# Sums over states of three of eight token tiles moved from VectorE to GpSimd, ScalarE and TensorE

## The diff under test

Three tiles, one of each piece, no longer have their sums on VectorE. Their 16 states are added up in a PSUM bank of their own, `heap`, by TensorE, which turns a block and adds it to the bank in one matmul. For tile 4, GpSimd multiplies hrows by C rows that were broadcast from memory (cbc), and TensorE turns the products onto the heap; VectorE adds the heap to y once. For tiles 0 and 6, TensorE turns hrows as before, ScalarE multiplies by C on its way out of hT into SBUF (hc), and TensorE turns that back onto the heap, on top of the turned y; VectorE multiplies the heap by the gate once, straight into yT, so the turn of y and its eviction fall away, and z of these tiles is projected with channels on the partitions. The bank comes from dA, which has two instead of three.

The B rows of the first two states are spread by a matmul, and VectorE makes their four products instead of GpSimd. Ten small constants come in one load. C rows are stored to memory beside the B rows. The chain at the end is cut into steps with slots of their own. All of SLOT has new values; GpSimd's products with the gates of the second half of the tokens (`pool_mg`) move from slots 126 and later to 163 and later, and TensorE's second expert matmuls of that half (`pe_m2`) from 148 and later to 185 and later.

```diff
+DC, DS, DTR = 4, 16, 16
+PRODUCED, SCALED = (4,), (0, 6)
+HEAPED = tuple(sorted(PRODUCED + SCALED))
...
-        NDA, GROUPS, NBU, NBB, NHT = 3, 3, 3, 3, 2
+        NDA, GROUPS, NBU, NHT = 2, 3, 3, 2
+        ROWS_BY_PE = 2
         carry = sb("carry", [P, DS, G])
         hrows = sb("hrows", [P, GROUPS * G, T])
         bu = [sb(f"bu{i}", [P, 2 * T]) for i in range(NBU)]
-        bbc = [sb(f"bbc{i}", [P, T]) for i in range(NBB)]
+        bbc = [sb(f"bbc{i}", [P, T]) for i in range(2)]
+        cbc = [sb(f"cbc{i}", [P, P]) for i in range(2)]
+        hc = sb("hc", [P, DI])
         own = [sb(f"own{i}", [P, T]) for i in range(2)]
 
         hT = [ps(f"hT{i}", [P, DI]) for i in range(NHT)]
         dA = [ps(f"dA{i}", [P, T]) for i in range(NDA)]
+        heap = ps("heap", [P, DI])
...
-        TURNS = [(q, j) for q in range(NQ) for j in TILES[q // DS]]
-        TURN_AT = {G * (q + 1) + (j - EDGES[q // DS]) * G // len(TILES[q // DS]): i for i, (q, j) in enumerate(TURNS)}
+        SINGLE = tuple(tuple(j for j in t if j not in PRODUCED) for t in TILES)
+        HEAP_TILE = tuple(next((j for j in t if j in HEAPED), None) for t in TILES)
+        TURNS = [(q, j) for q in range(NQ) for j in SINGLE[q // DS]]
+        TURN_AT = {G * (q + 1) + SINGLE[q // DS].index(j) * G // len(SINGLE[q // DS]): i for i, (q, j) in enumerate(TURNS)}
+        HEAPS = [q for q in range(NQ) if HEAP_TILE[q // DS] is not None]
...
+            def spread_c(q):
+
+                k, n = divmod(q, DS)
+                i = produced(q) - 1
+                w.wait_ge(s_bdram, 16 * (k + 1))
+                w.wait_ge(s_hc, i - 1)
+                eng.dma_start(cbc[i % 2][:, :], bc_dram[DS + n:DS + n + 1, HEAP_TILE[k] * P:(HEAP_TILE[k] + 1) * P].to_broadcast([P, P])
+                              ).then_inc(s_cbc[i % 2], 16)
...
-                eng.dma_start(ident[:, :], ident_in).then_inc(s_ident, 16)
-                eng.dma_start(nega[:, :, :], alog).then_inc(s_alog, 16)
-                for dst, src in ((win_s[:, :, 0:DI], win[:, :, 0:DI]), (wconv_s[:, :, :], wconv), (bconv_s[:, :], bconv)):
-                    eng.dma_start(dst, src).then_inc(s_win, 16)
-                for dst, src in ((d_s[:, :], dvec), (wx_s[:, :, :], wx), (wdt_s[:, :], wdt), (cent_s, cent),
-                                 (wrc_s[:, :, 0:E], wroute), (mb1_s[:, :], mb1)):
+                eng.dma_start(small_s[:, :], small).then_inc(s_small, 16)
+                eng.dma_start(win_s[:, :, 0:DI], win[:, :, 0:DI]).then_inc(s_win, 16)
+                for dst, src in ((wdt_s[:, :], wdt), (cent_s, cent)):
                     eng.dma_start(dst, src).then_inc(s_wfirst, 16)
...
+            def gather(q):
+
+                k, n = divmod(q, DS)
+                j = HEAP_TILE[k]
+                w.wait_ge(s_unheap, heaps_before(j))
+                if n == 0 and j in SCALED:
+                    w.wait_ge(s_yin, j + 1)
+                    for g in range(G):
+                        pe.matmul(heap[:, g * P:(g + 1) * P], y[:, j % RING, g * P:(g + 1) * P], ident[:, :], is_transpose=True,
+                                  start=(g == 0), stop=False, skip_group_check=True)
+                w.wait_ge(*filled(q))
+                for g in range(G):
+                    t = pe.matmul(heap[:, g * P:(g + 1) * P], hc[:, g * P:(g + 1) * P], ident[:, :], is_transpose=True,
+                                  start=(n == 0 and g == 0 and j in PRODUCED), stop=(n == DS - 1), skip_group_check=True)
+                t.then_inc(s_heap, 1)
...
+                for n in range(ROWS_BY_PE):
+                    t = pe.matmul(heap[:, n * W[0]:(n + 1) * W[0]], ident[0:XW, DTR + n:DTR + n + 1].to_broadcast([XW, P]),
+                                  brows[0:XW, 0:W[0]], start=True, stop=True)
+                t.then_inc(s_spread, 1)
...
+                if j in SCALED:
+                    for g in range(G):
+                        for kk in range(K):
+                            t = pe.matmul(side_ps[:, g * P:(g + 1) * P], win_s[:, kk, DI + g * P:DI + (g + 1) * P],
+                                          xnT[:, kk, j * P:(j + 1) * P], start=(kk == 0), stop=(kk == K - 1))
+                else:
+                    for kk in range(K):
+                        t = pe.matmul(side_ps[:, :], xnT[:, kk, j * P:(j + 1) * P], win_s[:, kk, DI:2 * DI],
+                                      start=(kk == 0), stop=(kk == K - 1))
...
             def late():
 
-                yield BEHIND
-                for n, j in enumerate(TILES[LAST]):
+                at = row("pe_late", 0)
+                for n, j in enumerate(j for j in TILES[LAST] if j not in SCALED):
+                    yield next(at)
                     w.wait_ge(s_lyz, n + 1)
                     turn_y(j, dA[n])
                 for n, j in enumerate(TILES[LAST]):
-                    w.wait_ge(s_yT, j + 1)
-                    project_out(j, (dA[2], pre_ps)[n], 0).then_inc(s_omm, 1)
+                    yield next(at)
+                    w.wait_ge(*outward(j))
+                    w.wait_ge(s_unheap, len(HEAPED))
+                    project_out(j, (heap, pre_ps)[n], 0).then_inc(s_omm, 1)
...
+            def products_in():
+                for i, at in enumerate(row("dve_bu", 0)):
+                    yield at
+                    q, g, n = BU[i]
+                    w.wait_ge(s_spread, 1)
+                    w.wait_ge(s_u, u_ready(0, g + n - 1))
+                    if i >= NBU:
+                        w.wait_ge(s_scan, G * BU[i - NBU][0] + BU[i - NBU][1] + BU[i - NBU][2])
+                    dve.tensor_tensor(bu_tile(i), xs[:, g:g + n, held(0)],
+                                      heap[:, q * W[0]:(q + 1) * W[0]].unsqueeze(1).to_broadcast([P, n, W[0]]),
+                                      ALU.mult).then_inc(s_bu0, 1)
...
+            def take_heap(k):
+
+                j = HEAP_TILE[k]
+                w.wait_ge(s_heap, DS * (heaps_before(j) + 1))
+                if j in SCALED:
+                    w.wait_ge(s_szm, j // J + 1)
+                    w.wait_ge(s_f2mm, EDGES[k] // 2)
+                    w.wait_ge(s_skip, EDGES[min(k + 2, NP)])
+                    dve.tensor_tensor(yT[:, :, j % J * P:(j % J + 1) * P], heap[:, :].rearrange("p (g t) -> p g t", g=G),
+                                      gz[:, j, :].rearrange("p (g t) -> p g t", g=G), ALU.mult).then_inc(s_unheap, 1)
+                else:
+                    w.wait_ge(s_yin, j + 1)
+                    dve.tensor_tensor(y[:, j % RING, :], heap[:, :], y[:, j % RING, :], ALU.add).then_inc(s_unheap, 1)
+
+            def heaps():
+                for k in range(NP):
+                    if HEAP_TILE[k] is not None:
+                        yield SLOT["dve_heap"][k][0]
+                        take_heap(k)
...
+            def scale_up(q):
+
+                k, n = divmod(q, DS)
+                j = HEAP_TILE[k]
+                i = TURNS.index((q, j))
+                w.wait_ge(s_hT, i + 1)
+                w.wait_ge(s_cT, k + 1)
+                w.wait_ge(s_heap, heaped(q) - 1)
+                act.activation(hc[:, :], hT[i % NHT][:, :], ACT.Copy, scale=cT[:, j, n:n + 1]).then_inc(s_hs, 1)
+
+            def scalings():
+                for k in range(NP):
+                    for n, at in enumerate(SLOT["act_scale"][k]):
+                        if HEAP_TILE[k] in SCALED:
+                            yield at
+                            scale_up(DS * k + n)
...
+            def mult(q):
+
+                k = q // DS
+                i = produced(q) - 1
+                at = (HEAP_TILE[k] - EDGES[k]) * P
+                row0 = q * G % (GROUPS * G)
+                w.wait_ge(s_cbc[i % 2], 16 * (i // 2 + 1))
+                w.wait_ge(s_scan, G * (q + 1))
+                w.wait_ge(s_heap, heaped(q) - 1)
+                pool.tensor_tensor(hc[:, :].rearrange("p (g t) -> p g t", g=G), hrows[:, row0:row0 + G, at:at + P],
+                                   cbc[i % 2][:, :].unsqueeze(1).to_broadcast([P, G, P]), ALU.mult).then_inc(s_hc, 1)
+
+            def mults():
+                for k in range(NP):
+                    for n, at in enumerate(SLOT["pool_mult"][k]):
+                        if HEAP_TILE[k] in PRODUCED:
+                            yield at
+                            mult(DS * k + n)
+
+            BU_SLOT = [G * q + g - AHEAD_BU if q >= ROWS_BY_PE else NEVER for q, g, _ in BU]
...
-            weave([Stream(f()) for f in (fill, rows_in, carries, post, moe, pre, late)], main, SLOTS)
+            weave([Stream(f()) for f in (fill, rows_in, carries, mults, post, moe, pre)], main, SLOTS)
```

More of the change, by code:

```diff
@@ L11 @@
 from contextlib import ExitStack
+import itertools
 import numpy as np
@@ L385, in build_block, with bu_ready, b_places, b_at @@
         BU_OF = [bu_of(s) for s in range(TOTAL)]
+        NBU0 = sum(at < ROWS_BY_PE for at, _, _ in BU)
         def bu_upto(q):
-            return sum(at <= q for at, _, _ in BU)
+            return sum(at <= q for at, _, _ in BU) - NBU0
```

(51 more changed lines are left out.)

362 lines of the change are left out of this document (211 added, 151 removed).

## What the kernel has to compute

```python
xn = layernorm(x)
xs, z = split(xn @ in_proj_w.T)             # 512 channels each
xs = silu(conv4(xs) + conv_b)
dt_r, Bm, Cm = split(xs @ x_proj_w.T)       # 16 + 16 + 16
dt = softplus(dt_r @ dt_proj_w.T + dt_proj_b)
# for each channel d and each state n of 16:
h[d, n] = exp(dt * A[d, n]) * h[d, n] + dt * Bm[n] * xs[d]
y[d] = sum_n h[d, n] * Cm[n] + D[d] * xs[d]
y = (y * silu(z)) @ out_proj_w.T
h = ln(y + xn);  f = leaky(h @ ffn_w1.T + ffn_b1) @ ffn_w2.T + ffn_b2
out = x + ln(f + h) + sum_e gate_e * (gelu(xn @ w1[e] + b1[e]) @ w2[e] + b2[e])
```

## Baseline

| | |
|---|---|
| time, median of 3 runs | 347.37 us (347.1 to 350.91) |
| the profiled execution: time, span of its slowest core | 348.84 us, 347.0 us |
| TensorE matmul | 263.2 us (76%) |
| VectorE | 291.8 us (84%) |
| ScalarE | 201.1 us (58%) |
| GpSimd | 222.1 us (64%) |
| chain that ended last | VectorE 26%, GpSimd 26%, issue 19%, TensorE 11%, DMA 11%, ScalarE 4% |

### Profiler output for the unedited kernel

How to read it: one execution, slowest core, us unless ns; L and a number is a source line. 1 busy time by engine, 2 the same in 40 slices (tenths; PEclk the granted TensorE clock), 3 DMA queues, 4 the chain that set the end, 5 groups by cost and what they waited for, 6 DMA issues and landing times.

```text
span 347.0 us, 3986 instructions; the slowest of 8 cores (338.0 to 347.0 us)
## 1 busy us (share of the span) xinstructions
PE 263.2 (76%) x1238; PEld 184.3 (53%) x1238; DVE 291.8 (84%) x463; ACT 201.1 (58%) x353; POOL 222.1 (64%) x192
## 2 busy tenths in 40 slices
PE   5886869987835434988889998853778797989774
PEld 4552355344424323867678444432556583777663
DVE  2755995988998698999998999997999689999534
ACT  3775774868997332596834555789255264642130
POOL 4318835196955779599895559795895856534211
PEclk9999956999995858899998999996899699999999
DMA  6842105114475648001021101016353122000100
GB/s 148 210 97 29 46 30 175 11 23 111 141 103 92 80 69 203 30 22 53 21 50 43 30 22 41 15 45 105 100 59 75 32 32 46 15 2 0 60 2 30
DMA packets 16005, 21.69 MB, mean 63 GB/s; under 512 B 2728, under 2 KB 10576, under 8 KB 15728
## 3 DMA queue, kind: packets, MB, share of 16 engines
q1 hardware_dynamic: 15984, 21.44, 28.8%
HBM read 20.29 MB, written 1.15 MB: 62 GB/s over the span
## 4 chain that ended last, share of the span: by engine, by line
DVE 26%; POOL 26%; issue 19%; PE 11%; DMA 11%; ACT 4%; POOLq 0%; DVEq 0%; SPq 0%; ACTq 0%
POOL bu L1399 17%; DVE hrows L911 13%; DVE y L924 8%; DMA grow<-g_rows 6%; POOL hid L1566 4%; DMA bbc<-b_rows 3%; PE moe_ps L891 2%; POOL y L1495 2%; PE hT L587 2%; PE moe_ps L860 2%; POOL xs L1474 1%; DMA b_rows<-brows 1%; ACT hid L1381 1%; PE side_ps L755 1%; POOL carry L1407 1%
## 5 line engine op out<-in xcount | busy, mean ns | idle before, releaser
L1399 POOL TENSOR_TENSOR bu<-xs,bbc 128x1024 f32<-128x1024 f32 (+2 forms) x66 | 150.7, 2296 | 29.5 <-DVE hrows L911 21.4
L911 DVE TENSOR_TENSOR_SCAN hrows<-dA,carry,bu 128x256 f32<-128x256 f32 (+1 forms) x122 | 114.7, 985 | 9.2 <-POOL carry L1407 3.4
L1153 ACT ACTIVATE dA<-dt,nega 128x256 f32<-128x256 f32 (+1 forms) x174 | 88.6, 540 | 54.1 <-DVE hrows L911 53.8
L587 PE MATMUL hT<-ident,hrows 128*128 128x128 f32 x512 | 83.3, 301 | 45.3 <-DVE y L924 24.3
L587 PEld LDWEIGHTS hT<-ident,hrows 128*128 128x128 f32 x512 | 63.8, 154 | 77.8 <-DVE hrows L911 35.7
L924 DVE SCALAR_TENSOR_TENSOR y<-hT,cT,y 128x512 f32<-128x512 f32 x128 | 89.9, 736 | 8.9 <-PE hT L587 8.2
L911 DVE TENSOR_TENSOR_SCAN hrows<-dA,bu 128x256 f32<-128x256 f32 x52 | 32.6, 671 | 9.5 <-POOL bu L1399 4.8
L870 PE MATMUL moe_ps<-xnT,m_s 128*128 128x512 f32 x64 | 32.1, 626 | 2.1 <-ACT hid L1369 2.1
L891 PE MATMUL moe_ps<-m_s,hid 128*128 128x256 f32 x128 | 31.9, 401 | 0.0
L1566 POOL TENSOR_TENSOR hid<-hid,grow 128x512 f32<-128x512 f32 x16 | 20.1, 1274 | 17.1 <-DMA grow<-g_rows 17.1
L891 PEld LDWEIGHTS moe_ps<-m_s,hid 128*128 128x128 f32 x128 | 25.8, 204 | 3.9
(11 more groups left out here) (200 smaller groups left out, 369.6 us busy)
## 6 DMA issues: line engine op xcount, KB each, us to landing
bbc<-b_rows SPq DMA_DIRECT2D x32, 128.0 KB, 4.5
bbc<-b_rows SPq DMA_DIRECT2D x16, 256.0 KB, 4.3
grow<-g_rows SPq DMA_DIRECT2D x16, 256.0 KB, 5.1
m_s<-in_m SPq DMA_DIRECT2D x2, 1024.0 KB, 11.6
win_s<-in_win SPq DMA_DIRECT2D x2, 512.0 KB, 7.3
f_s<-in_f SPq DMA_DIRECT2D x2, 512.0 KB, 5.7
xres<-in_x SPq DMA_DIRECT2D x1, 1024.0 KB, 10.9
out_y<-h SPq DMA_DIRECT2D x3, 256.0 KB, 2.2
```

Source lines behind the costliest of these rows:

```text
L587: t = pe.transpose(hT[i % NHT][:, g * P:(g + 1) * P], hrows[:, (q * G + g) % (GROUPS * G), at:at + P], ident[:, :])
L911: dve.tensor_tensor_scan(hrows[:, s % (GROUPS * G), 0:W[k]], dA_tile(s), bu_tile(i)[:, r, :], carry[:, n, g:g + 1] if k else 0.0, ALU.mult ...
L1153: act.activation(dA_tile(s), dt[:, g, held(k)], ACT.Exp, scale=nega[:, g, n:n + 1]).then_inc(s_dA, 1)
L1399: pool.tensor_tensor(bu_tile(i), xs[:, blk, held(k)], bbc[q % NBB][:, 0:W[k]].unsqueeze(1).to_broadcast([P, n, W[k]]), ALU.mult).then_inc( ...
```

## Timing with the edit

The kernel now needs 1.9% more time.

| | before | after |
|---|---|---|
| time, median | 347.24 us (346.12 to 350.91, 4 executions) | 352.50 us (349.09 to 361.85, 4 executions) |
| ratio to the kernel before | | 1.0191, 95% interval 1.0128 to 1.0255 |
| profiled execution: time, span of its slowest core | 348.84, 347.0 us | 349.09, 347.2 us |
| TensorE matmul busy | 263.2 us (76%) | 285.9 us (82%) |
| VectorE busy | 291.8 us (84%) | 275.5 us (79%) |

The account below looks back on a forecast made before the run. VectorE was taken to bound the kernel over most of its length. Gains of 6 + 4 + 5 + 6 + 1 = 22 us, less 2 for the bank, gave 347.4 - 20 = 327 us, between 316 and 343.

Parts of the forecast that it names:

- 35 us of work taken from VectorE: Whole kernel: 48 of VectorE's 128 sums over states, at 0.736 us, are taken away, 11.8 us from each of three pieces.
- Start, 6 us gained by the B rows on TensorE: Start: DMAs of 4.14 and 5.11 us give way to a matmul and small VectorE products, estimated 3 us; 6 us gained.
- First piece, 4 us gained of the 11.8 us of sums: First piece: VectorE is not full there, so only 4 us of its 11.8 us of sums count as gained.
- Second piece, 5 us gained, GpSimd becoming the limit: Second piece: GpSimd takes sixteen products, 20 us, and becomes the limit; its second-half expert products move behind; 5 us gained.
- Third piece, 6 us gained, TensorE becoming the limit: Last piece: all 11.8 us lie on the path, but TensorE gets 64 more transposes, 10.4 us; 6 us gained.
- End, 1 us gained: End of the kernel: one tile is finished earlier instead of beside the other, 1 us gained.
- The bank, 2 us lost: PSUM bank of dA that is given up: 2 us taken off the summed gain of 22 us.
- The strongest way to the other side: GpSimd and TensorE stretch pieces two and three by 20 and 10 us: about 354 us; slower by over 1% had 0.08.

## Looking back

### Why the prediction was wrong

It forecast 327 us in a range of 316 to 343, faster with 0.86. Measured were 352.5 us against 347.2 us, and on one chip with both, 353.5 against 353.1 us. On a core whose clock is not held down the change gained 3 us (340.9 to 337.9 us) where the sum said 20.

**The main cause**, as far as a run shows one alone, is the PSUM bank that was taken from dA for the heap. The kernel before with nothing changed but two banks going round instead of three took 358.7 us on cores at full clock instead of 340.1 us: 18.6 us. The prediction named the bank and took 2 us for it. The loss fell in the first piece (88.0 to 93.3 us against 80.0 to 81.2) and in the second (142 to 147 us against 132 to 138), none in the third.

How much of the 18.6 us is in the kernel after is not shown. Its slots were made anew for two banks, and those of the test for three; a kernel with the heap and three banks for dA could not be had, since all eight banks are in use. The Trainium skill, page "PSUM — Partial Sum Buffer", section "Specifications (TRN2)", states 8 banks of 2 KiB per partition, 512 fp32 values each; the kernel's eight tiles of 512 columns agree. If the bank cost the same in the new order, the other parts would be worth about 21 us. The trace of after speaks for less. ScalarE stood for a bank that was still unread for 82.1 us in the test and 48.9 us in the kernel before, but only 45.3 us after. VectorE's wait for dA rose from 8.4 to 16.7 us over the run, and nearly all of that in the first piece, from 6.2 to 14.9 us. Those 9 us are what can be pointed at of the bank in the kernel after, and not all of it need be the bank's: with tile 0 back on VectorE, which spares ScalarE 16 scalings there, the wait was still 12.6 us.

The mechanism: ScalarE works its list in order. With three banks it can make decays further ahead of VectorE, and so has time for its long operations. With two it stands sooner before a dA whose bank is unread, and what lies behind in its list comes late. The change then fills ScalarE itself, with 32 scalings of 0.68 us. The longest wait came behind the gelu: VectorE's and ScalarE's operations of after on core 4:

```profile
104.77 2.39 DVE L1067 TENSOR_TENSOR_SCAN hrows<-own,bu 128x256 f32<-128x256 f32 x2
112.40 1.27 DVE L1067 TENSOR_TENSOR_SCAN hrows<-dA,bu 128x256 f32<-128x256 f32 x2 [5.24 <-ACT dA L1350]
```

```profile
101.37 1.28 ACT L1602 ACT_TABLE_LOAD   x1
102.67 3.71 ACT L1602 ACTIVATE hid<-hid 128x2048 f32<-128x2048 f32 x2
106.40 1.28 ACT L1487 ACT_TABLE_LOAD   x1
107.69 1.91 ACT L1487 ACTIVATE gz<-gz 128x2048 f32<-128x2048 f32 x1
109.62 1.28 ACT L1604 ACT_TABLE_LOAD   x1
110.91 0.69 ACT L1513 ACTIVATE hc<-hT,cT 128x512 f32<-128x512 f32 x1
111.50 1.66 ACT L1350 ACTIVATE dA<-dt,small_s 128x256 f32<-128x256 f32 x4
```

Ten microseconds of ScalarE in one block outlast the decays made ahead, the last four of which are in SBUF; VectorE stands for 5.24 us, and even then a scaling goes first. In the kernel before the same block took 9.5 us on core 4 (96.89 to 106.43 us), and VectorE's longest wait for dA was 2.3 us.

**A second part, for which the prediction had no term,** is that VectorE itself got slower. It counted 35 us of work taken from VectorE; on two cores at full clock its busy time fell from 290.9 to 273.0 us, 18 us. Of the rest, 8.6 us are the scans whose decay lies in SBUF. Over the eight cores of after, 51 of 144 such scans took 0.90 to 4.61 us instead of 0.67 or 1.27, and 5 of 144 in the kernel before; all 51 began while a product of GpSimd was running or within 0.1 us of its start, and most ended 0.55 us (the short ones) or 1.08 us (the long ones) after that product. None of 1392 scans with their decay in PSUM was lengthened in either kernel. So these scans stood until GpSimd was done, with VectorE counted as busy: 8 to 11 us per core after, under 2 us before. One small operation of VectorE likewise took 2.44 us instead of 0.34. A further 2.6 us are the four products of the first B rows, and 2.1 us the three that empty the heap. No run changed the place of these decays alone, so what this costs in time, and why they meet GpSimd's products more often in the new order, is not shown.

**Why it was slower and not 3 us faster.** The time is that of the slowest core, and in each of the six executions of the kernel after in the first comparison one pair of cores or more was held at 0.81, with TensorE busy for 38.4 of 40 us in such a stretch. Held cores took 349.1 us in the median and up to 360 us, the others 337.4 us. The profiled execution of the kernel before, the only one of that comparison whose clocks are known, had no such pair, and three of its four times there, 346.1 to 347.4 us, lie no more than 0.01 us over the lowest of 47 later executions with a held pair (347.36 us). Beside each other on a further chip both were held alike (15 of 32 pairs after, 38 of 68 before), and the difference was gone. So the 5 us go with which executions had held cores, as far as can be seen; that the change makes holding likelier is not shown, and 192 extra matmuls in the kernel before did not. The change does leave TensorE fuller: a held core of the kernel before took 8 us more than one at full clock (348.9 against 340.9 us) and one of the kernel after 12 us (350.1 against 337.9 us), which cancels its 3 us where the metric looks. Leaving out 150 matmuls of the heap brought held cores down to 344.9 us, which fits.

The terms of the forecast, one by one, with what two cores at full clock show:

- *Start, 6 us gained by the B rows on TensorE.* Lost 5.2 us. The two DMAs of 9.25 us did leave the chain. But VectorE did the later tiles' norms in their shadow, and the new order put these between the taps of the convolution, and a dA with two table loads of 1.28 us between the softplus parts. With that order put back the scans started hardly earlier (30.5 to 32.2 us), as the norms then stood ahead of the products that VectorE now has to make. The step that failed is that removed latency was taken as time gained, without asking what ran beneath it.
- *First piece, 4 us gained of the 11.8 us of sums.* Lost 4.3 us. The 4 us were about right: with tile 0 put back on VectorE the piece took 4 to 5 us more, and the whole kernel 5.5 us more (343.4 us). What the forecast left out are 9 us more of waits for dA and over 6 us by which VectorE's other work grew there (the lengthened scans 3.3, one small operation 2.1, one product of the B rows 1.2).
- *Second piece, 5 us gained, GpSimd becoming the limit.* 8.7 us gained. GpSimd was busy for 38.1 of 40 us in the middle, as expected, and VectorE for 39.6 us beside it, but 5 us of VectorE's time in the piece is standing behind GpSimd's products. With tile 4 put back, in an order not made for it, a full-clock core took 355.1 us, 17 us more.
- *Third piece, 6 us gained, TensorE becoming the limit.* 8.3 us gained. TensorE was busy for 39.6 of 40 us from 280 to 320 us, up from 35.7, and VectorE's list still ended sooner. With three quarters of the turns onto the heap left out, a full-clock core took 337.1 us: they cost it less than 1 us.
- *End, 1 us gained.* 1.2 us on this pair of cores, but nothing on five of the eight cores of before, whose end took 30.2 us against 30.5.
- *The bank, 2 us lost.* 18.6 us if made alone, 9 us of VectorE's waits can be pointed at in the new order. This is the term that was mis-sized most.

The strongest way to the other side was put as GpSimd and TensorE stretching their pieces, with 354 us. The time came near that number by luck, not in that way: on cores at full clock those two pieces gained.

### What to carry to other kernels

A buffer between two in-order engines has a price that no busy share shows; before one of three is given away, try the old kernel with two. A DMA on the critical path at the start is worth only what is not being done beneath it. After work is moved from one engine to another, compare the mean length of the operations that stayed: an engine can be counted as busy while it stands. And where the slowest core of a chip is measured, read each core's clock in every execution, and compare cores at full clock, before a few microseconds are put down to the code.

### What the runs showed of the hardware

VectorE's scans with both their inputs in SBUF stood while an operation of GpSimd that had begun before them ran, and those with one input in PSUM did not: in the kernel after, 36 scans on eight cores began more than 0.1 us behind the start of a long operation of GpSimd, and all were lengthened, to 0.90 us or more from 0.67 and to 2.42 us or more from 1.27; over 800 scans with a decay in PSUM began so too, and none took longer than usual.

The chip held TensorE's clock in pairs of cores, 0 and 1, 2 and 3, 4 and 5, 6 and 7, each pair for itself: in the profiled execution of after, cores 0 and 1 stood at 0.81 for most of the time from 145 to 290 us (between the two levels of 1.2 and 2.4 GHz that the rest of the trace shows, as 0.50 and 1.00), while cores 2 and 3 beside them were at 0.50 or 1.00 throughout. It came and went from execution to execution of the same kernel, and with it 8 to 12 us. With zeros as the data of 640 matmuls of the kernel after, 5 of 40 pairs were held, against 42 of 100 in the kernel before; but the kernel before with 192 matmuls added, on real data, had 9 of 40, so the share varies without zeros too. The Trainium skill, page "TensorE: Matmul & The Clock Gate", section "Seeing it yourself", tells of a peak-current limiter that sets the clock to 13/16, 0.8125, and is not tripped by operands of all zeros. The 0.81 of the trace agrees; no run here had zeros in all its matmuls. The page has it take a whole die of four cores at once; here pairs of one die differed, and the measurement decides.
